# A four-layer graph kernel: the first stage in another VectorE order, tokens kept through the first attention, network and support product in one pipeline

## The chip, the cores and the metric

The kernel runs on one core of a Trainium2 chip. The metric is the device time of one execution in microseconds (us), as the median of several runs. A profile comes from one execution.

In the program, TensorE is `pe` (PE, with its weight loads as PEld), VectorE is `dve` (DVE), ScalarE is `act` (ACT), GpSimd is `pool` (POOL), and SyncE, which issues the DMAs, is `sp` (SP).

## What is computed

There are 2048 tokens of 512 features and one 0/1 adjacency matrix `adj` of 2048x2048. Four layers follow one another, each on the normalised and rectified tokens, each added to them:

```
h = relu(layernorm(x));  x = x + L0(h, adj)
h = relu(layernorm(x));  x = x + L1(h, adj)
h = relu(layernorm(x));  x = x + L2(h, adj)
h = relu(layernorm(x));  x = x + L3(h, adj)

L0: seq = (h @ W_seq) in 16 heads; scores = leaky(a1.seq_i + a2.seq_j);
    attn = softmax(scores + (1 - adj) * -65500); elu((attn @ seq) @ W_out + b_out)
L1: the same kind of attention in 8 heads, elu, then four dense layers
    512 -> 256 -> 128 -> 256 -> 512 with biases, relu after the first three
L2: act_quant(h) @ weight_quant(weight), relu, act_quant again (4 bits),
    then adj @ the result (the "support product" is the first product)
L3: S = D^-1/2 ((A + A^T)/2 + I) D^-1/2 with A = adj; A @ (S @ h)
```

In the kernel L3 is worked as two products with stored matrices: one with the sum of A, its transpose and a diagonal, one with A.

## The kernel before

Tokens are in 16 tiles of 128 rows (`NT`), four tiles to a chunk (`CH`, `NC` = 4 chunks). Each stage is one block in which every engine has its own list of instructions in the order in which the code writes them; semaphores say when one may go on. Nothing but that written order and the waits sets who works when. Tiles for partial results lie in SBUF, and PSUM banks are allotted per stage.

- **The first stage** (`prepare`, L118): the adjacency matrix comes in and is turned tile by tile into a byte matrix `AT8`; the tokens `k.X` come in, are normalised per chunk, and PE makes the values and scores of the 16 heads (L323, `v_ps`). The matrix of weights is first multiplied by the two attention vectors and added up over each head (`weighted` L382, `fold` L389): the first vector's product on DVE, the second's on POOL. POOL later does the same for the second layer's weights (`w1_prod`), and DVE adds those up after tiles 6 and 10. For each tile t, DVE's list has `group` (row counts and score rows out of PSUM, L213, L215), `rowless(t+1)` (`mark`, L207), two `transposed` steps (`AT8`, L222), the additions of `w1_prod` if due, `statistics` (L201) of the next chunk's tiles, and after the second tile of a chunk `norm` of the next (L365 to L377, which waits for ACT's root, L265).
- **Attention 0 and 1** (`attend`): head after head; SP brings the next head's row of scores.
- **The middle stage** (`middle`, L714): the attention result is divided (POOL, `o`, L768), turned (PE, L778) and multiplied by `W_out`; elu, the addition to X (DVE), the norm, and the values of the second layer. It begins by loading `W_out`, `b_out` and X (4 MB) again, since `k.X` is not kept through attention 0, and writes the new X to DRAM (`x1_dram`) by chunks.
- **The network stage** (`finish1`, L986): POOL divides (`m_st`, L1100), DVE adds the mean for rows without neighbours (L1033) and takes the minimum with 0 (L1034), ACT takes the exponential (L1111), DVE adds the two parts (`m_en`, L1041), PE turns (L1153), ACT copies (`m_eT`, L1116). The four dense layers are done for a whole chunk in a row on PE (L1167, L1172, L1177, L1185), with ACT's biases and Relus between (L1123). DVE adds the bias b4 (L1046), then X (L1048). Meanwhile DVE puts the diagonal into the byte matrix `S8` (L1065, L1066), POOL adds `AT8` to it (L1092) and subtracts the marks of rows without neighbours (L1094).
- **The support stage** (`support`, L1193): one norm over all 16 tiles, then per tile: normalise (ACT), cap (DVE), round (POOL and DVE), turn (PE, L1333), copy (ACT), product (PE, L1345), Relu (ACT, L1308), and the second quantisation (DVE, L1250 to L1252). PE first adds up the columns of `S8` (`degree`, L1350).
- **The propagation** (`propagate`, L1366): three rounds of 16 products on PE (L1423); POOL copies for each the column of matrix that PE loads (`col`, L1399), two buffers ahead.

## Time and profile before

| | |
|---|---|
| median of three runs | 1410.91 us (1409.48 to 1411.39) |
| the profiled execution | 1408.6 us; its span 1406.8 us |
| granted clock of PE, mean | 0.959 of full speed |
| busy: PE, DVE, ACT, POOL | 1266.4 (90%), 987.4 (70%), 799.9 (57%), 142.6 us (10%) |
| first stage | 0 to 130.3 us of the span |
| attention 0 | 139.2 to 523.6 |
| middle stage | 523.9 to 677 |
| attention 1 | 686 to 965 |
| network stage | 965.1 to 1076 |
| support stage | 1076.2 to 1121.1 |
| propagation | 1121.4 to 1406.8 |

Times in the rows below count from the start of the span. A row of the timeline gives start, duration, engine, line and operation, output and inputs by name, form, how many instructions the row joins, and in brackets how long the engine was idle before it and what ended that.

### The profile page before, as it was taken

How to read it: one execution, taken by the hardware profiler on the slowest of the kernel's cores; microseconds unless marked ns; L12 is line 12 of the kernel's file. 1: busy time of each engine (PE TensorE's matmuls, PEld its weight loads, DVE VectorE, ACT ScalarE, POOL GpSimd, SP SyncE). 2: the span in 40 equal slices, each digit the busy share in tenths (PEclk: the TensorE clock that was granted, in tenths of full speed). 3: DMA queues.
4: the chain of work that ended last, by engine and by line, in shares of the span. 5: the costliest groups of instructions: out<-in, count | busy, mean ns of one | idle time of the engine just before them, and what ended most of it. 6: DMA issues, size and time to landing. Idle time of an engine off the chain costs nothing. (4 is left out here: it accounts for less than half of the span.)

```text
span 1406.8 us, 42529 instructions
## 1 busy us (share of the span) xinstructions
PE 1266.4 (90%) x19434; PEld 985.1 (70%) x19442; DVE 987.4 (70%) x1275; ACT 799.9 (57%) x746; POOL 142.6 (10%) x140
## 2 busy tenths in 40 slices
PE   4786899999999976999599999994997699999998
PEld 3665899999999973667499999994444244444444
DVE  5766999999999964664699888875796965221111
ACT  3455999999999912554489998941323633000000
POOL 1010000000000001110000000002782211100100
PEclk9998899999999997999899999996998999999999
DMA  9653001010111004100101001005200000000110
GB/s 349 241 154 128 32 33 62 33 63 33 63 39 57 33 23 166 61 31 32 61 34 34 34 34 34 34 4 190 95 1 1 1 0 1 0 0 0 40 42 37
DMA packets 27399, 81.15 MB, mean 58 GB/s; under 512 B 2736, under 2 KB 5680, under 8 KB 22096
## 3 DMA queue, kind: packets, MB, share of 16 engines
q1 hardware_dynamic: 27232, 78.59, 15.6%
q8 instruction: 146, 2.39, 0.7%
q14 instruction: 21, 0.17, 0.0%
HBM read 65.80 MB, written 12.78 MB: 56 GB/s over the span
## 5 line engine op out<-in xcount | busy, mean ns | idle before, releaser
L558 ACT ACTIVATE neg<-abc,bc 128x2048 int8<-128x2048 f32 x282 | 536.8, 1998 | 5.0 <-PEq L420 5.0
L698 PE MATMUL att_ps<-pair,AT 128*128 128x66 f16 x4096 | 370.5, 192 | 12.6 <-DVE neg L615 12.5
L698 PEld LDWEIGHTS att_ps<-pair,AT 128*128 128x128 fp8e4 x4096 | 366.6, 98 | 15.6 <-issue 9.9
L700 PE MATMUL att_ps<-pair,neg 128*128 128x132 f16 x4096 | 371.0, 221 | 0.0
L700 PEld LDWEIGHTS att_ps<-pair,neg 128*128 128x128 fp8e4 x4096 | 368.0, 96 | 0.0
L694 PE MATMUL att_ps<-pair,pos 128*128 128x66 f16 x4096 | 262.9, 193 | 12.7 <-DVE pos L618 10.7
L694 PEld LDWEIGHTS att_ps<-pair,pos 128*128 128x128 fp8e3 (+1 forms) x4096 | 261.0, 97 | 14.2 <-issue 12.8
L694 PE MATMUL att_ps<-pair,neg 128*128 128x66 f16 x4096 | 262.7, 194 | 0.4 <-issue 0.4
L694 PEld LDWEIGHTS att_ps<-pair,neg 128*128 128x128 fp8e3 (+1 forms) x4096 | 261.1, 98 | 0.5 <-issue 0.5
L615 DVE TENSOR_TENSOR neg<-neg,AT 128x2048 int32<-128x2048 int32 (+1 forms) x104 | 220.5, 2121 | 0.3
L605 DVE TENSOR_SCALAR neg<-abc,bc 128x2048 uint8<-128x2048 f32 x102 | 129.3, 1280 | 0.0
L626 DVE TENSOR_TENSOR raw<-att_ps,rc 128x396 f32<-128x396 f32 (+1 forms) x144 | 64.1, 514 | 60.1 <-PE att_ps L694 39.5
L1423 PE MATMUL l_ps<-V,col 128*128 128x512 f16 x448 | 96.9, 379 | 0.0
L1423 PE MATMUL l_ps<-Y,col 128*128 128x512 f16 x448 | 96.9, 379 | 0.0
L1423 PEld LDWEIGHTS l_ps<-V,col 128*128 128x128 fp8e3 x448 | 43.8, 98 | 52.9
L1423 PEld LDWEIGHTS l_ps<-Y,col 128*128 128x128 fp8e4 x448 | 43.8, 98 | 52.9
L1536 DVE SCALAR_TENSOR_TENSOR X<-l_ps,l_fac,X 128x512 f32 x16 | 12.0, 751 | 96.9 <-PE l_ps L1423 86.2
L618 DVE TENSOR_TENSOR pos<-neg,AT 128x2048 int32<-128x2048 int32 (+1 forms) x36 | 74.0, 2055 | 1.2
L323 PE MATMUL v_ps<-w,hT 128*128 128x272 f32 x256 | 67.3, 420 | 6.2 <-DVE w L389 6.2
L768 POOL TENSOR_TENSOR o<-V,den 128x512 f32<-128x512 f32 x16 | 17.8, 1115 | 519.3 <-DVE den L953 442.6
L1477 ACT ACTIVATE Y<-l_z 128x512 f32 x16 | 10.1, 631 | 96.1 <-DVE l_z L1528 96.1
L323 PEld LDWEIGHTS v_ps<-w,hT 128*128 128x128 f32 x256 | 51.5, 207 | 17.3 <-issue 6.6
(213 smaller groups left out, 1550.6 us busy)
## 6 DMA issues: line engine op xcount, KB each, us to landing
abc<-a_dram SPq DMA_DIRECT2D x24, 1024.0 KB, 4.6
X<-in_x SPq DMA_DIRECT2D x8, 1024.0 KB, 13.3
abc<-in_adj SPq DMA_DIRECT2D x8, 1024.0 KB, 9.0
stage<-in_adj SPq DMA_DIRECT2D x8, 1024.0 KB, 6.1
a_dram<-a SPq DMA_DIRECT2D x16, 256.0 KB, 5.5
x_dram<-X SPq DMA_DIRECT2D x4, 1024.0 KB, 5.7
S<-a_dram SPq DMA_DIRECT2D x4, 1024.0 KB, 9.1
X<-x_dram SPq DMA_DIRECT2D x1, 4096.0 KB, 17.4
```

What stands on the lines that cost most here:

```text
L323: last = pe.matmul(psV[s][:, 0:HD + H], hT[t % 3][:, f, :], w[:, f, s, :], start=(f == 0), stop=(f == KT - 1))
L558: last = act.activation(neg[:, c, :].bitcast(I8), abc[h % 2][:], ACT.Sign, bias=k.bc[:, 0, c, h:h + 1])
L605: last = dve.tensor_scalar(neg[:, c, :], abc[h % 2][:], k.bc[:, 1, c, h:h + 1], EDGE, ALU.is_lt, ALU.mult)
L615: dve.tensor_tensor(nb[:, sl], nb[:, sl], at[:, sl], ALU.bitwise_and).then_inc(cut, 1)
L618: dve.tensor_tensor(pos[:].bitcast(I32)[:, sl], nb[:, sl], at[:, sl], ALU.bitwise_xor).then_inc(pos_made, 1)
L626: dve.tensor_tensor(raw[:, ts], ps[:, (BG * h + b) % 8, 0:n * CW_].rearrange("p (t s w) -> p t s w", t=n, s=SLOTS)[:, :, :, 0:W], k.rc[:, ...
L694: last = pe.matmul(ps[:, bank, o + s * WP:o + (s + 1) * WP], m[:, c, cols].bitcast(view), pair[b][:, c, s, l, :], start=first and s == 0 a ...
L698: pe.matmul(ps[:, bank, o:o + 2 * W], k.AT8[:, c, cols].bitcast(FP8), pair[b][:, c, 0].rearrange("p l w -> p (l w)"), start=first, stop=la ...
L700: last = pe.matmul(ps[:, bank, o:o + 4 * W], neg[:, c, cols].bitcast(FP8), pair[b][:, c, 1:3].rearrange("p s l w -> p (s l w)"), start=Fal ...
L768: pool.tensor_tensor(o[t % 2][:].rearrange("p (h d) -> p h d", h=H0), k.V[:, t, :].rearrange("p (h d) -> p h d", h=H0), k.den[:, t, :].uns ...
L1423: last = pe.matmul(ps[:, bank, :], col[s % 2][:, c, :].bitcast(FP8E3 if r == 1 else FP8), moving(c, m), start=(c == 0 and m == 0), stop=(c ...
L1536: dve.scalar_tensor_tensor(x, ps[:, s, :], fac2[:, ds(t + s, 1)], x, ALU.mult, ALU.add).then_inc(taken, 1)
```

## The change

**First stage.** Both products `weighted` are DVE's now, in the order product, fold, product, fold; PE waits for the first half of the weights and then for the second. In DVE's list of a tile, `statistics`, `norm` and the additions of `w1_prod` come first, then `group`, `transposed`, and `rowless(t+1)` last.

```diff
-            pool.wait_ge(wl_in, 64)
-            weighted(pool, prod[1], w, av[:, 1, :]).then_inc(multiplied, 1)
...
-            weighted(dve, prod[0], w, av[:, 0, :]).then_inc(folded, 1)
-            dve.wait_ge(folded, 1)
-            fold(dve, w, H, 0, prod[0]).then_inc(folded, 1)
-            dve.wait_ge(multiplied, 1)
-            fold(dve, w, H, 1, prod[1]).then_inc(folded, 1)
+            for j in range(2):
+                weighted(dve, prod[j], w, av[:, j, :]).then_inc(folded, 1)
+                dve.wait_ge(folded, 2 * j + 1)
+                fold(dve, w, H, j, prod[j]).then_inc(folded, 1)
...
             for t in range(NT):
-                group(t)
-                if t + 1 < NT:
-                    rowless(t + 1)
-                for s in range(2):
-                    transposed(t, s)
-                if t in (6, 10):
...
                 c, s = divmod(t, CH)
                 if c + 1 < NC and s < 2:
                     statistics(CH * (c + 1) + 2 * s)
                     statistics(CH * (c + 1) + 2 * s + 1)
                 if c + 1 < NC and s == 1:
                     norm(c + 1)
+                if t in (6, 10):
...
+                group(t)
+                for s in range(2):
+                    transposed(t, s)
+                if t + 1 < NT:
+                    rowless(t + 1)
```

On DVE, from the weights to the start of the third tile, the list was this (`w` the weights, `V` the room for the product, `rowcnt` the row counts, `arow` the score rows, `mv`, `rv`, `sd`, `rstd` and `nmr` the norm's small tiles):

```order
L382 TENSOR_TENSOR V<-w,av 128x2048
L389 TENSOR_REDUCE w<-V 128x16 x8
L207 SCALAR_TENSOR_TENSOR mark<-rowcnt,ident 128x128
L215 TENSOR_SCALAR empties<-r_ps 128x128
L207 SCALAR_TENSOR_TENSOR mark<-rowcnt,ident 128x128
L222 SCALAR_TENSOR_TENSOR AT<-adj_ps,empties 128x8x128 x2
L201 BN_STATS bn<-X 128x6 x2
L213 COPY arow<-r_ps 16x128
L215 TENSOR_SCALAR empties<-r_ps 128x128
L207 SCALAR_TENSOR_TENSOR mark<-rowcnt,ident 128x128
L222 SCALAR_TENSOR_TENSOR AT<-adj_ps,empties 128x8x128 x2
L201 BN_STATS bn<-X 128x6 x2
```

and is now

```order
L379 TENSOR_TENSOR V<-w,av 128x2048
L386 TENSOR_REDUCE w<-V 128x16 x4
L379 TENSOR_TENSOR V<-w,av 128x2048
L386 TENSOR_REDUCE w<-V 128x16 x4
L205 SCALAR_TENSOR_TENSOR mark<-rowcnt,ident 128x128
L199 BN_STATS bn<-X 128x6 x2
L213 TENSOR_SCALAR empties<-r_ps 128x128
L220 SCALAR_TENSOR_TENSOR AT<-adj_ps,empties 128x8x128 x2
L205 SCALAR_TENSOR_TENSOR mark<-rowcnt,ident 128x128
L199 BN_STATS bn<-X 128x6 x2
L365 BN_AGGR mv<-bn 128x2 x4
L368 TENSOR_SCALAR rv<-mv 128x4
```

The second product stands between two halves of the reductions, and the norm's first steps (the last two rows) come with the second tile, ahead of its `empties` and `AT` and not behind them and a third `mark`.

**Tokens kept.** `k.X` stays in SBUF through attention 0; `W_out` and `b_out` are loaded by SP at the head of attention 0. The middle stage loads no X; it writes X plus the last layer's bias b4, added by POOL (`biased`), tile by tile.

```diff
         def _(sp):
+            if i == 0:
+                sp.dma_start(k.wout[:], k.w_out.rearrange("(k p) n -> p k n", p=P)).then_inc(k.wout_in, 16)
+                sp.dma_start(k.bout[:], k.b_out.unsqueeze(0).to_broadcast([P, D])).then_inc(k.wout_in, 16)
...
+            def biased(t):
+                if t == 0:
+                    pool.wait_ge(b4_in, 16)
+                if t >= 2:
+                    pool.wait_ge(x_out[t % 2], 16 * (t // 2))
+                pool.wait_ge(x_made, t + 1)
+                pool.tensor_tensor(xb[t % 2][:], k.X[:, t, :], b4[:], ALU.add).then_inc(xb_made, 1)
```

**One pipeline.** `finish1` and `support` become one function, `late`, of slots g = -8 to 23. In slot g = 4c + s PE does a part of chunk c's layers, turns tile g+5, and turns and multiplies tiles g-6 and g-7 of the support product; the norm of each chunk is made by itself in the first slot of the next. The division is written in place and ACT makes a Relu beside the exponential. The transposed tiles, the turned and the multiplied support tiles have one PSUM buffer each, the last layer two. The additions to `S8` have left it. The slot lists of PE, DVE, ACT and POOL:

```diff
+            for g in range(-5, SLOTS):
+                c, s = divmod(g, CH)
+                layers = 0 <= c < NC
+                if s == 0 and 1 <= c <= NC:
+                    fourth(c - 1, 1)
+                if layers:
+                    if s < 2:
+                        first(c, s)
+                    elif s == 2:
+                        second(c)
+                    else:
+                        fourth(c, 0)
+                if within(g + 5):
+                    turn(g + 5)
+                if layers and s == 2:
+                    third(c)
+                if within(g - 6):
+                    q_turn(g - 6)
+                if within(g - 7):
+                    product(g - 7)
+                if 1 <= c <= NC and s == 2:
...
+                    for t in range(CH * (c - 1), CH * c):
+                        degree(t)
...
+            for g in range(-7, SLOTS):
+                c, s = divmod(g, CH)
+                if within(g - 6):
+                    integer(g - 6)
+                if within(g + 6):
+                    encode(g + 6)
+                if within(g - 5):
+                    cap(g - 5)
+                if s == CH - 1 and 0 <= c < NC:
+                    out(CH * c)
+                    out(CH * c + 1)
+                if s == 0 and 1 <= c <= NC:
+                    out(g - 2)
+                    out(g - 1)
+                    norm(c - 1)
+                if within(g + 7):
+                    mixed(g + 7)
+                if within(g - 8):
+                    quantised(g - 8)
+                if within(g - 7):
+                    y_cap(g - 7)
...
+            for g in range(-6, SLOTS):
...
+                if within(g + 6):
+                    expo(g + 6)
+                if layers and s == 2:
+                    relus(c, (2,))
+                    if within(g + 5):
+                        encoded(g + 5)
+                if within(g - 5):
+                    normed(g - 5)
+                if s == 0 and 1 <= c <= NC:
+                    root(c - 1)
...
+                    relus(c, ((0,), (1,), (3, 4), ())[s])
+                if within(g + 5) and not (layers and s == 2):
+                    encoded(g + 5)
+                if within(g - 6):
+                    q_copied(g - 6)
...
+                if within(g - 7):
+                    rectified(g - 7)
...
+            for g in range(-8, SLOTS):
+                if within(g + 8):
+                    divided(g + 8)
+                if within(g - 5):
+                    h_round(g - 5)
+                if within(g - 7):
+                    y_round(g - 7)
```

On PE, one chunk of the network stage was this (`m_psT` the turned tile, `m_psM` the layers, `m_psO` the last layer):

```order
L1167 MATMUL m_psM<-m_eT,m_w 128x512 x8
L1153 MATMUL m_psT<-ident,m_en 128x128 x4
L1172 MATMUL m_psM<-m_o,w 128x512 x2
L1153 MATMUL m_psT<-ident,m_en 128x128 x4
L1177 MATMUL m_psM<-m_o,w 128x512 x2
L1153 MATMUL m_psT<-ident,m_en 128x128 x4
L1185 MATMUL m_psO<-w,m_o 128x512 x8
```

and three slots of a chunk are now this (`q_psT`, `q_psS` and `q_psD` the support product's turned tile, its product and the degree):

```order
L1281 MATMUL m_psO<-m_w,m_o 128x512 x4
L1257 MATMUL m_psM<-m_eT,m_w 128x512 x4
L1225 MATMUL m_psT<-ident,m_e 128x128 x4
L1233 MATMUL q_psT<-identb,q_x 128x128 x4
L1241 MATMUL q_psS<-wq,q_T 128x512 x4
L1257 MATMUL m_psM<-m_eT,m_w 128x512 x4
L1225 MATMUL m_psT<-ident,m_e 128x128 x4
L1233 MATMUL q_psT<-identb,q_x 128x128 x4
L1241 MATMUL q_psS<-wq,q_T 128x512 x4
L1265 MATMUL m_psM<-m_o,m_w 128x512 x2
L1225 MATMUL m_psT<-ident,m_e 128x128 x4
L1271 MATMUL m_psM<-m_o,m_w 128x512 x2
```

The layers' parts now alternate with a turn and a support product of tiles that are eleven and twelve behind, and the last layer's second half has moved to the head of the next chunk.

**Propagation.** The diagonal and the additions to `S8` are done here: the diagonal at the head of DVE's list, the additions on POOL between the columns of the first round. The marks are subtracted where the second round's columns are made.

```diff
+            for t in range(NT):
+                columns(0, t, t % 2, k.AT8, t < 2)
+                if t == 0:
+                    pool.wait_ge(diag_made, 2)
+                summed(t)
+            pool.wait_ge(s8_made, NT)
...
+            dve.tensor_scalar(I20[:], k.ident[:], 2 * EDGE, None, ALU.mult).then_inc(diag_made, 1)
+            dve.wait_ge(diag_made, 1)
...
+            dve.tensor_tensor(body, body, I20[:].unsqueeze(1).to_broadcast([P, NT - 1, P]), ALU.max)
+            dve.tensor_tensor(k.S8[:, NT - 1, N - P:N], k.S8[:, NT - 1, N - P:N], I20[:], ALU.max).then_inc(diag_made, 1)
```

## Rows read from the trace of the kernel before

**Rows 1.** Timeline of PE, first stage: the first four value products.

```profile
21.02 5.65 PE L323 MATMUL v_ps<-w,hT 128*128 128x272 f32 x16 [6.20 <-DVE w L389]
...
28.07 3.83 PE L323 MATMUL v_ps<-w,hT 128*128 128x272 f32 x16
...
33.41 3.83 PE L323 MATMUL v_ps<-w,hT 128*128 128x272 f32 x16
...
46.11 5.00 PE L323 MATMUL v_ps<-w,hT 128*128 128x272 f32 x16
```

**Rows 2.** Timeline of DVE, POOL and ACT, first stage.

```profile
11.71 6.67 DVE L382 TENSOR_TENSOR V<-w,av 128x2048 f32<-128x2048 f32 x1 [0.83 <-DMA w<-in_W]
...
18.41 4.83 DVE L389 TENSOR_REDUCE w<-V 128x16 f32<-128x512 f32 x8
...
34.05 4.51 POOL L382 TENSOR_TENSOR w_prod<-w,av 128x2048 f32<-128x2048 f32 x1 [17.82 <-DMA av<-in_a]
...
34.32 4.39 DVE L207 SCALAR_TENSOR_TENSOR mark<-rowcnt,ident 128x128 f32<-128x128 f32 x1 [1.10 <-ACT a L286]
...
42.82 0.21 ACT L265 ACTIVATE sd<-rv 128x4 f32<-128x4 f32 x1 [8.05 <-DVE rv L371]
...
68.60 0.21 ACT L265 ACTIVATE sd<-rv 128x4 f32<-128x4 f32 x1 [3.95 <-DVE rv L371]
...
79.43 3.80 DVE L207 SCALAR_TENSOR_TENSOR mark<-rowcnt,ident 128x128 f32<-128x128 f32 x1 [0.57 <-ACT a L286]
```

**Rows 3.** The page's costliest groups: busy us, mean ns of one, idle before.

```profile
L615 DVE TENSOR_TENSOR neg<-neg,AT 128x2048 int32<-128x2048 int32 (+1 forms) x104 | 220.5, 2121 | 0.3
```

**Rows 4.** Timeline of POOL and PE, start of the middle stage.

```profile
525.72 2.05 POOL L768 TENSOR_TENSOR o<-V,den 128x512 f32<-128x512 f32 x2 [442.63 <-DVE den L953]
...
530.68 1.12 PE L778 MATMUL o_psT<-ident,o 128*128 128x128 f32 x4 [10.78 <-DMA bout<-in_b_out]
```

**Rows 5.** Timeline of PE, network stage: the first layer of chunk 0.

```profile
983.96 8.69 PE L1167 MATMUL m_psM<-m_eT,m_w 128*128 128x512 f32 x16 [4.12 <-DMA b<-in_m_b]
```

**Rows 6.** Windows of network and support stage: length, busy us by engine (instructions), clock.

```profile
965.00:984.00 19.00, 4.24 (x17) 3.04 (x17) 14.52 (x20) 5.31 (x9) 8.53 (x6) 0.50 0.98 333
...
sum 156.20, PE 115.74 PEld 56.62 DVE 129.81 ACT 63.08 POOL 79.90; mean PE 28.94 PEld 14.16 DVE 32.45 ACT 15.77 POOL 19.98
```

**Rows 7.** Timeline of DVE, network stage: one step, without and beside POOL.

```profile
969.68 0.75 DVE L1033 SCALAR_TENSOR_TENSOR m_st<-meanV,ecol,m_st 128x512 f32<-128x512 f32 x1
...
1001.45 1.64 DVE L1033 SCALAR_TENSOR_TENSOR m_st<-meanV,ecol,m_st 128x512 f32<-128x512 f32 x1
```

**Rows 8.** Timeline of PE and DVE, support stage: one tile's turn, product and cap.

```profile
1098.66 0.40 PE L1333 MATMUL q_psT<-identb,q_x 128*128 128x128 bf16 x4 [1.19 <-DVE q_x L1244]
...
1098.89 1.03 PE L1345 MATMUL q_psS<-wq,q_T 128*128 128x512 bf16 x4
...
1101.36 0.48 DVE L1250 TENSOR_SCALAR q_y<-q_y,scal 128x512 f32<-128x512 f32 x1
```

**Rows 9.** Groups of network and support stage: busy us, mean ns of one.

```profile
L1111 ACT ACTIVATE m_e<-m_e 128x512 f32<-128x512 f32 x16 | 10.0, 629 | 45.6 <-DVE m_e L1034 45.6
...
L1048 DVE TENSOR_TENSOR X<-X,m_z 128x512 f32<-128x512 f32 x16 | 17.8, 1115 | 0.6
...
L1034 DVE TENSOR_SCALAR m_e<-m_st 128x512 f32<-128x512 f32 x16 | 15.3, 954 | 0.6
```

**Rows 10.** Timeline of ACT, middle stage: a table load.

```profile
562.85 1.28 ACT L849 ACT_TABLE_LOAD   x1
```

**Rows 11.** Timeline of DVE, PE and POOL, the diagonal and the propagation's first round.

```profile
979.01 2.39 DVE L1065 TENSOR_TENSOR S<-S,I 128x1920 uint8<-128x1920 uint8 x1 [0.53 <-DMA S<-a_dram]
...
981.32 1.12 DVE L1066 TENSOR_TENSOR S<-S,I 128x128 uint8<-128x128 uint8 x1
...
1122.13 18.07 PE L1423 MATMUL l_ps<-Q,col 128*128 128x512 bf16 x81 [3.75 <-POOL col L1399]
...
1129.38 0.62 POOL L1399 COPY col<-AT 128x512 int32 x1 [2.84 <-PE l_ps L1423]
```

More of the change, by code:

```diff
@@ L1285, in _ @@
+            dve.wait_ge(deg_done, NT)
+            dve.scalar_tensor_tensor(k.deg[:], k.rowcnt[:], EDGE_E3 / EDGE, psD[:], ALU.mult, ALU.add)
         @block.scalar
         def _(act):
[L1287 to L1295 removed]
@@ new lines, in relus @@
+            def relus(c, rs):
+                for r in rs:
+                    dst, bias = ((o1[:, 0, :], b1[:, 0:1]), (o1[:, 1, :], b1[:, 1:2]), (o2[:], b2[:]),
+                                 (o3[:, 0, :], b3[:, 0:1]), (o3[:, 1, :], b3[:, 1:2]))[r]
+                    if r >= 3 and c:
+                        act.wait_ge(p_done, CH * c)
+                    act.wait_ge(layer, RELUS * c + r + 1)
+                    act.activation(dst, psM[(r + 1) % 2][:] if r > 1 else psM[r][:], ACT.Relu, bias=bias).then_inc(relu, 1)
@@ L1351, in degree, with first @@
                 last.then_inc(deg_done, 1)
-            pe.wait_ge(ones_set, 1)
-            for t in range(NT):
-                degree(t)
-            turn(0, 0)
-            chunks(pe, chunk)
+            def first(c, r):
+                if r == 0:
+                    pe.wait_ge(eT_made, CH * c + CH)
+                if c:
+                    pe.wait_ge(relu, RELUS * (c - 1) + 4 + r)
+                elif r == 0:
+                    pe.wait_ge(w1_in, 32)
+                for f in range(KT):
+                    last = pe.matmul(psM[r][:], w1[:, f, r * P:(r + 1) * P], eT[c % 2][:, f, :], start=(f == 0), stop=(f == KT - 1))
+                last.then_inc(layer, 1)
@@ new lines, in second, with third @@
+            def second(c):
+                if c == 0:
+                    pe.wait_ge(w_in, 80)
+                pe.wait_ge(relu, RELUS * c + 2)
+                for f in range(2):
+                    last = pe.matmul(psM[1][:], w2[:, f, :], o1[:, f, :], start=(f == 0), stop=(f == 1))
+                last.then_inc(layer, 1)
+            def third(c):
+                pe.wait_ge(relu, RELUS * c + 3)
+                for r in range(2):
+                    pe.matmul(psM[r][:], w3[:, r * P:(r + 1) * P], o2[:], start=True, stop=True).then_inc(layer, 1)
```

523 lines of the change are left out of this document (203 added, 320 removed).

## The prediction

> **What bounds the kernel now.** I read the windows of engine busy time by stage first, then the timeline of each stage that the change touches, in order of time, asking of every idle stretch of TensorE (PE) what ended it. The four stages touched are the first (0 to 130 us), the middle one, the network with the support product, and the propagation. The two attention stages are not touched, apart from two loads that now stand at the head of SP's list in attention 0; SP has nothing else to issue there for a whole head, so I cost them at nothing.
>
> In the first stage the reader is to see the pace and its breaks: the value product of one tile starts 5.34 us after that of the tile before (28.07 to 33.41), but the first has waited 6.20 us for VectorE (DVE), and the fourth starts 12.70 after the third, 7.36 over the pace [rows 1]. Rows 2 show why: one small step of DVE (`mark`, 128x128) takes 4.39 us, because GpSimd (POOL) multiplies two 128x2048 tiles from 34.05 to 38.56 and DVE's step ends only then. The layer norm of the next four tiles stands behind it in DVE's list, and ScalarE (ACT), whose list is as strict, waits 8.05 us for it at the root. The same root waits 3.95 us for the third and, once more, for the fourth group of tiles, and POOL's second product holds a `mark` for 3.80 [rows 2].
>
> In the middle stage PE begins 10.78 us after its last work, when the bias has landed, though the first divided tile could have been there sooner [rows 4]. In the network and support stages (156.2 us) PE is busy for 115.74, DVE for 129.81, ACT for 63.08 and POOL for 79.90 [rows 6]: PE and DVE bound it in turns, and the support product with its short hand-overs leaves PE idle.
>
> **The change, part by part.** A negative number is a gain.
>
> *First stage, start.* The product that POOL took goes to DVE, so DVE's own is no longer beside one of POOL's. It took 6.67 there [rows 2]; an operation of the same 128x2048 size with two 4-byte inputs takes 2.12 where POOL is idle [rows 3]. DVE starts at 11.71 as before, product 2.15, four reductions of 4.83/8 = 0.60 each, 2.4, and once more: the first half of the weights is ready at 16.3, the second at 20.8, against 23.2 before. PE does the first half's matmuls (half of 5.65) between the two, so the second value product moves from 28.07 to about 24.5: −3.5. If PE is as slow in the second as it was in the first (5.65 for 3.83), it is 26.5: −1.6.
>
> *First stage, the norms.* The norm is now called ahead of `group`, `transposed` and `rowless`. If tile 1's value product is at 24.5, its DVE work is done at about 33.2, before POOL's product begins at 34.05; then the break of 7.36 is no longer norm plus block. The `mark` behind it still ends at 38.6, so only 2.0 more is won by the fourth product: it starts at 46.11 − 5.5 = 40.6. For the two later norms ACT's wait of 3.95 becomes one of about 1.5, at the price that DVE itself stops for ACT's root (some 2 us, until ACT has done what stands before it): I take −1.6 each. The block of 3.80 by POOL's second product stays in part; with the norm no longer behind it I take −1.7. Sum: −5.5 − 3.2 − 1.7 = −10.4. If the first norm is itself caught by POOL (second product at 26.5), the first 5.5 shrink to nothing and the rest stays: −4.9. These are the two ends; I take −10.4, since 24.5 follows from the warm rows.
>
> *Tokens kept.* The bias wait ends: POOL's first divided tile is there at 525.72 + 2.05/2 = 526.8, and PE can begin then instead of at 530.68 [rows 4]: −3.9. The reload of 4 MB goes; nothing waited for it. POOL gets 16 additions of X and bias, each about 1.03 (2.05/2), 16.4 in all in a stage of 153 us where it has 16 others of that size: hidden, and if POOL were late, the next thing late would be only the write of x1, for which nobody waits before the network. −3.9, between −3.9 and 0 should another wait take its place at once.
>
> *Network and support product in one pipeline.* The matmuls are the same. What goes is the support stage's own time with PE idle; what comes is a start in which POOL streams 14 divisions back to back, and an end of eight slots for the last tiles.
> Start: before, PE began the first layer at 983.96, having waited 4.12 for a bias [rows 5]. That wait goes, as w1 and b1 are loaded first: 979.8 at best, and with a Relu added to each of four tiles, as wide as the Exp of 0.63 [rows 9], about 983. Against it DVE's step beside POOL takes 1.64 instead of 0.75 [rows 7]; with two such steps a tile takes 1.64 + 0.63 + 0.63 + 1.64 = 4.5 in place of 2.8, and four tiles 6.8 more: 989.8. I take the slow end: POOL runs its first 14 divisions, each 2.05/2 = 1.03 or more [rows 4], in one go beside most of it.
> Sixteen slots: of PE's 115.74 [rows 6], 4.24 were before 984, and six tiles' support parts of 0.40 + 1.03 [rows 8] are left for the end, 8.6: 102.9 remain, 6.4 a slot. Added up by chunks (the first has no support tile in it yet, the last fewer turns) I get 20, 25.6, 28.4 and 26.5, 100.5 together, so the slots end at 1090.3.
> End: the last chunk's outputs and norm 8, then six slots in which one tile goes through DVE, PE, ACT and DVE: from its turn at 1098.66 over the product and ACT's Relu to the end of DVE's 0.48 at 1101.84 are 3.2 [rows 8], with DVE's rounding 3.4; and about 1 at the end: 29.6. Sum: 1119.9, against 1121.1 before: −1.2.
> DVE has 129.81/16 = 8.11 us of work per tile before, of which one 0.95 and one 1.12 go [rows 6, 9]: 6.0 a slot beside 6.3 of PE (100.5/16). With so little between them, and 102.9 by the row, I add 2 us of hand-overs: +0.8 for the whole part. Bounds: −9 (start at 983, no hand-overs: 0.8 − 8.8, and 1 of the end) to +15 (the rival below).
> ACT changes tables for each chunk's root: a load takes 1.28 [rows 10]. ACT has 63.08/16 + 0.63 = 4.6 us of a slot of 6.3, so five loads, 6.4 in all, are hidden; the first layer's Relu stands behind the root, but PE wants its result only two slots on.
> The Trainium skill, "ScalarE: Activation LUTs", section "What ACT_TABLE_LOAD costs", gives each switch 1.28 us and a drain of 1.38 beside it, and its section on table sets wants work batched by set, which speaks against a root in every chunk. Rows 10 agree in the 1.28, but show no drain; by the page's drain alone the sum would be 5 x 1.38 = 6.9 worse if all of it came through, an estimate. It is rival E below, which is priced by rows.
>
> *Propagation.* The addition of the two matrices leaves the network (16 of POOL's operations and a second 16) and is done between the first columns. The diagonal, 2.39 + 1.12 on DVE, is now first; POOL's second column waits for it and for one addition (1.27 and more before), about 0.25 + 3.51 + 1.5 + 0.62 = 5.9 after the start. PE's first product starts at 1122.13 as before, 0.7 in, and takes the 0.62 + 2.84 = 3.46 that lie between two of POOL's columns, so the second began 4.2 in [rows 11]; it will begin some 6.3 in: +2.1. The fifteen others: one copy and one addition, about 2.2, against 3.46, hidden by the two buffers; for the waits of the second round +0.4. Together +2.5, bounds 0 and +6.
>
> Sum: −10.4 − 3.9 + 0.8 + 2.5 = −11.0 against the profiled execution of 1408.6, which is 0.16% under the median of 1410.91. Against the median: 1399.9, so I say 1400.
>
> **The rivals.**
> *A, the norm is caught by POOL.* If PE is slow in its first products, the first stage gains 4.9: 1405. For it: the first product before took 5.65 and the next 3.83 [rows 1]. Against it: DVE is ready 2.4 us earlier.
> *B, all covers hold.* The start of the network is not held up by POOL (−6.8) and the slots need no hand-overs (−2): 1391. For it: POOL loses 32 operations in this stage. Against: POOL's divisions come in one run.
> *C, slower: the slot is set by the chain of DVE and ACT, not by PE.* Every engine's list is fixed per slot; DVE has eight steps that each wait for another engine, with single buffers between PE and ACT. The twelve slots of chunks 1 to 3 then take 8.0 (DVE's 8.11 of before) instead of 6.7 (80.5/12): 12 x 1.3 = +15.6, 1415.6. It decides from DVE's 6.0 plus waits over 6.7 a slot on. For it: DVE was busy for 129.81 of these 156.2 us before [rows 6]. Against: part of that was waiting for POOL, whose 79.90 fall.
> *D, cancelled.* Half of C (+8) with A's first stage: 1411 to 1413, no change. The pipeline would do what it says, but give back what it takes out.
> *E, the table loads come through.* If ACT reaches each root late, so that the load and the Relu behind it hold up PE, five loads of 1.28 are added: +6.4, 1406. For it: ACT's list is strict, and a root waits for a chain on DVE. Against: 1.7 us of ACT's slot are free, and the Relu's result is wanted two slots on. This is the direction in which "ScalarE: Activation LUTs" of the Trainium skill points.
>
> **How the numbers follow.** The forecast has 0.36, A 0.16, B 0.16, E 0.08, C 0.14, D 0.10. About 0.2% (2.8 us) is what a measurement of this kernel can tell from no change. Faster by more: the forecast, A, B and E, 0.76. Same: D, 0.10. Slower: C, 0.14. The range 1388 to 1414 holds the forecast, A, B, E and D; it leaves out most of C above, and about as much below, where B's gains add to more in the first stage.
>
> **What would show it.** First stage: the second value product at 24.5 and the fourth at 40 to 41, the stage's end 10 earlier. If the fourth is at 46 minus 1 or 2, it is A. Middle: PE's first turn at the end of POOL's first tile. Pipeline: the first layer about 24 us after attention 1, slots of 6.5 to 7 with PE waiting little; slots of 8 with DVE busy throughout are C. The stage about 156 long. Propagation: the second product 5.6 us after the first, not 3.5. The forecast is wrong if the pipeline takes 10 us less or more than that, or if the first stage doesn't gain.

## The result and the profile after

The changed kernel takes 1389.97 us (median of four, 1385.48 to 1390.20) against 1411.15 for the kernel before in the same comparison: a ratio of 0.9841, with a 95% interval of 0.9821 to 0.9860. It is 21 us faster; 1400 had been forecast, 11 us faster. The sign was right; the largest part, the pipeline, had been forecast as slightly slower and gained most.

The profiled execution of the changed kernel took 1389.93 us, its span 1388.0, 18.8 less than before. Where the 18.8 lie is read off by the starts of the same events in both timelines:

| stretch | before | after | difference | forecast |
|---|---|---|---|---|
| start to the last turn of scores of the first stage | 127.75 | 122.07 | −5.7 | −10.4 |
| last product of attention 0 to the middle stage's first turn | 10.78 | 7.00 | −3.8 | −3.9 |
| from there to the middle stage's last turn | 144.25 | 142.49 | −1.8 | 0 |
| attention 1 with its factors | 286.28 | 287.85 | +1.6 | 0 |
| last product of attention 1 to the first layer | 22.75 | 26.43 | +3.7 | +5.8 |
| first layer to the propagation's first product | 138.17 | 124.51 | −13.7 | −5.0 |
| from there to the end | 284.67 | 285.49 | +0.8 | +2.5 |

Attention 0 with its factors, between the first two rows, took 392.15 before and 392.16 after. Attention 1 is not touched either. In profiles of kernels that differ elsewhere its length from the first factor to its last product lies between 283.0 and 284.8, and with the kernel before it was 282.88, with the change 284.43; the 1.6 is not put down to the change. The clock granted around the factors was 0.72 in this profile and 0.89 in that of before.

**The first stage**, PE's value products of the first four tiles (the first two rows are the two halves of the first; compare [rows 1]):

```profile
16.62 3.97 PE L320 MATMUL v_ps<-w,hT 128*128 128x272 f32 x8 [1.80 <-ACT hT L276]
21.23 3.99 PE L320 MATMUL v_ps<-w,hT 128*128 128x272 f32 x8 [0.64 <-DVE w L386]
...
26.67 3.83 PE L320 MATMUL v_ps<-w,hT 128*128 128x272 f32 x16
...
32.01 3.83 PE L320 MATMUL v_ps<-w,hT 128*128 128x272 f32 x16
...
45.32 4.02 PE L320 MATMUL v_ps<-w,hT 128*128 128x272 f32 x16
```

The second product comes 1.4 earlier than in [rows 1], but the break before the fourth is 13.3, not smaller than the 12.7 of before. DVE and POOL show why:

```profile
33.57 0.18 DVE L370 RECIPROCAL rstd<-sd 128x4 f32<-128x4 f32 x1 [3.22 <-ACT sd L262]
...
34.17 4.38 DVE L407 TENSOR_SCALAR sd<-sd 128x4 f32<-128x4 f32 x1
...
34.03 4.50 POOL L379 TENSOR_TENSOR wout<-w,rc 128x2048 f32<-128x2048 f32 x1 [32.17 <-DMA rc<-in_a]
```

In [rows 2] a `mark` was held; now it is a step of the norm itself, which has come there after 3.22 us of waiting for ACT's root. That is rival A's mechanism, and in this profile its condition too: the second product is at 26.67, where A had 26.5.

It is not so in every execution. Seven of the runs below have the changed first stage, and in the profiles of six of them the second product is at 24.7. This is one of the six, the run with POOL's divisions held:

```profile
31.62 0.18 DVE L370 RECIPROCAL rstd<-sd 128x4 f32<-128x4 f32 x1 [3.21 <-ACT sd L262]
...
35.67 4.57 DVE L205 SCALAR_TENSOR_TENSOR mark<-rowcnt,ident 128x128 f32<-128x128 f32 x1
...
35.58 4.51 POOL L379 TENSOR_TENSOR wout<-w,rc 128x2048 f32<-128x2048 f32 x1 [33.72 <-DMA rc<-in_a]
...
40.29 0.80 PE L331 MATMUL r_ps<-mark,ones 128*128 128x128 f32 x2 [6.29 <-DVE mark L205]
...
43.44 4.01 PE L320 MATMUL v_ps<-w,hT 128*128 128x272 f32 x16
```

Here the norm is through at 32.8, before POOL's product, which waits longer for its load. POOL then holds a `mark` until 40.2, PE stands 6.29 for it and goes on at a granted clock of 0.50, and the fourth value product is at 43.44: 18.7 after the second, as in the changed kernel's own profile.

**The middle stage** begins when POOL's first divided tile is there, as the prediction had it; in [rows 4] it was a DMA. The second row is PE's wait for the sum over the support weights, and the last, from the profile of before, the same wait there:

```profile
521.23 1.09 PE L789 MATMUL o_psT<-ident,o 128*128 128x128 f32 x4 [7.00 <-POOL o L775]
...
535.40 0.38 PE L836 MATMUL h_psS<-wstat,ones 128*128 128x1 f32 x2 [2.47 <-DVE wstat L937]
```

```profile
546.49 0.38 PE L825 MATMUL h_psS<-wstat,ones 128*128 128x1 f32 x2 [4.02 <-DVE wstat L927]
```

**The pipeline**, by windows (start, layers, end, sum; length, busy us by engine with instructions, granted clock):

```profile
951.60:978.00 26.40, 5.37 (x21) 3.78 (x21) 17.51 (x24) 8.50 (x15) 17.63 (x14) 0.54 0.82 288
978.00:1073.90 95.90, 91.85 (x473) 45.80 (x473) 57.25 (x124) 58.60 (x93) 17.80 (x23) 0.98 0.06 23
1073.90:1102.50 28.60, 15.47 (x117) 6.90 (x116) 15.03 (x41) 11.29 (x18) 8.36 (x12) 0.61 0.00 0
sum 150.90, PE 112.69 PEld 56.47 DVE 89.79 ACT 78.39 POOL 43.79; mean PE 37.56 PEld 18.82 DVE 29.93 ACT 26.13 POOL 14.60
```

Beside [rows 6]: over the layers PE is busy for 91.85 of 95.90, DVE for 57.25, that is 3.6 a slot. So the slots are PE's. In the end stretch the granted clock is 0.61, and a tile's product takes 1.91 where [rows 8] had 1.03:

```profile
1093.93 0.61 PE L1233 MATMUL q_psT<-identb,q_x 128*128 128x128 bf16 x4 [1.64 <-DVE q_x L1096]
1094.34 1.91 PE L1241 MATMUL q_psS<-wq,q_T 128*128 128x512 bf16 x4
...
1102.51 27.73 PE L1388 MATMUL l_ps<-Q,col 128*128 128x512 bf16 x117 [3.53 <-POOL col L1359]
```

At the start DVE runs beside POOL's 14 divisions: a tile takes 3.90 (4.5 had been forecast), with both DVE steps drawn out as in [rows 7], and 2.71 as soon as POOL has stopped, at 974.4:

```profile
960.75 1.09 DVE L1075 SCALAR_TENSOR_TENSOR m_e<-m_e,V 128x512 f32<-128x512 f32 x1 [1.36 <-ACT V L1150]
961.77 1.53 DVE L1070 SCALAR_TENSOR_TENSOR V<-meanV,ecol,V 128x512 f32<-128x512 f32 x1
...
979.05 0.69 DVE L1075 SCALAR_TENSOR_TENSOR m_e<-m_e,V 128x512 f32<-128x512 f32 x1 [1.36 <-ACT V L1150]
979.66 0.75 DVE L1070 SCALAR_TENSOR_TENSOR V<-meanV,ecol,V 128x512 f32<-128x512 f32 x1
```

### The profile page after: what moved, and what is told of

Read it like the earlier page. It is cut to its first block and busy times, and to the rows that moved or that the text cites. A ratio compares the mean times of both kernels' runs of the same rounds, so it can differ in the third digit from the quotient of the medians.

```text
span 1388.0 us, 42433 instructions
## 1 busy us (share of the span) xinstructions
PE 1265.2 (91%) x19442; PEld 985.6 (71%) x19442; DVE 950.1 (68%) x1250; ACT 815.2 (59%) x769; POOL 154.2 (11%) x155
## 5 line engine op out<-in xcount | busy, mean ns | idle before, releaser
L775 POOL TENSOR_TENSOR o<-V,den 128x512 f32<-128x512 f32 x16 | 20.9, 1310 | 446.8 <-DVE den L963 445.6
L797 PE MATMUL o_psO<-wout,o0T 128*128 128x512 f32 x128 | 61.6, 627 | 0.0
```

What stands on the lines that cost most here:

```text
L797: last = pe.matmul(psO[t % 2][:], oT[t % 2][:, f, :], w[:, f, :], start=(f == 0), stop=(f == KT - 1))
```

## The experiments

Twelve kernels were run, all of them edits of the changed kernel. Medians are of four executions (five in the last), and the executions of one kernel lie 1.5 to 7.7 us apart. So a part of a few microseconds is read from the lengths in each run's own trace, beside the median. The intervals of most single edits overlap that of the changed kernel (0.9821 to 0.9860); that of the last run does not.

**One part taken back at a time.** *The whole first stage as before:*

```diff
+            pool.wait_ge(wl_in, 64)
+            weighted(pool, prod[1], w, av[:, 1, :]).then_inc(multiplied, 1)
...
-            for j in range(2):
-                weighted(dve, prod[j], w, av[:, j, :]).then_inc(folded, 1)
```

> The changed kernel with its first stage as before (POOL makes the second product, VectorE's order per tile as before); all else as changed. Theory (the parts add up, each gaining what its own stretch shows: first stage -5.7, middle -5.5, pipeline -10.0, propagation +0.8, attention 1 +1.5): TensorE's first turn of the middle stage comes 5.7 us later (526.9 instead of 521.2), all later stages keep their lengths, and the time is about 1395.5. Rival (what the first stage gains is partly an advantage that later stages would give back, or that the kept weights cost the first stage): less than 3 us more than the changed kernel, 1390 to 1393.

Measured: 1393.52 us (ratio to before 0.9854, 0.9830 to 0.9878). The first stage ends at 128.98 instead of 122.07, so the part is worth 6.9 in the trace. Of that the span shows 4.2, because attention 1 was 1.4 and the middle stage 1.2 shorter in this profile. The middle stage's first turn still waits 7.00, so the parts are separate. The median, 3.6 over the changed kernel's, lies between the theory's 5.5 and the rival's 3 and settles nothing by itself.

*The loads taken back to the start of the middle stage:*

```diff
         def _(sp):
+            sp.dma_start(k.wout[:], k.w_out.rearrange("(k p) n -> p k n", p=P)).then_inc(k.wout_in, 16)
+            sp.dma_start(k.bout[:], k.b_out.unsqueeze(0).to_broadcast([P, D])).then_inc(k.wout_in, 16)
+            for c in range(NC):
+                sp.dma_start(k.X[:, CH * c:CH * c + CH, :], ...).then_inc(x_in[c], 16)
```

> The changed kernel, but W_out, b_out and X are loaded again at the start of the middle stage, as before. The writes of X plus b4 by tiles stay as changed. Theory: the middle stage loses what it had gained, 3.8 us at its first turn and up to 1.7 at the sum over the support weights, whose load now again stands behind 5 MB: about 1395.4, with TensorE's wait for the bias back (10 us). Rival (the first turn alone counts, the sum was late for another reason): +3.8, 1393.8. Rival (the gain came from the writes by tiles, not from the loads): no change, 1390.

Measured: 1394.72 us (0.9876, 0.9859 to 0.9893). PE's wait is back at 10.71, and the stretch from there to the last turn at 144.34 against 142.49: together 5.6. Both parts of the theory hold: the first turn, and 1.9 for the support weights' sum, for whose load DVE and, through it, PE waited (POOL waited for the load of b4):

```profile
537.53 2.29 DVE L940 TENSOR_REDUCE wstat<-abc 128x1 f32<-128x2048 f32 x1 [1.67 <-DMA abc<-in_w]
...
539.88 0.46 PE L838 MATMUL h_psS<-wstat,ones 128*128 128x1 f32 x2 [4.24 <-DVE wstat L940]
```

The writes by tiles are unchanged in this run and gain nothing.

*The old network, support and propagation stages, after the changed rest:*

> The changed kernel's first stage, middle stage and kept tokens with the old network stage, support stage and propagation. The last layer's bias is added twice. Theory: the pipeline is worth 10.0 us of which the propagation gives back 0.8: about 1399.1, with 160.9 us from the last product of attention 1 to the first of the propagation. Rival (the prediction: the pipeline is worth nothing, -0.8 + 2.5 us, and the rest of the gain is chance or attention): 1388 to 1391.

Measured: 1397.76 us (0.9880, 0.9852 to 0.9909). From the last product of attention 1 to the first of the propagation 160.35 against 150.94: the pipeline is worth 9.4 in the trace and 7.8 in the medians. The prediction's "+0.8" falls. The old propagation then took 285.60 from its first product, the new one 285.49: moving the additions to S8 there costs nothing that the traces show. Both begin at a granted clock of 0.50.

*Only VectorE's order per tile taken back, both products staying on VectorE:*

```diff
             for t in range(NT):
+                group(t)
+                if t + 1 < NT:
+                    rowless(t + 1)
+                for s in range(2):
+                    transposed(t, s)
...
-                group(t)
-                for s in range(2):
-                    transposed(t, s)
-                if t + 1 < NT:
-                    rowless(t + 1)
```

> The changed kernel with both products on VectorE but VectorE's order per tile in the first stage as before. Theory: of the first stage's 5.7 us the earlier start gives only the 1.4 that the second value product shows (26.67 for 28.07), the order gives the other 4.3: time about 1394.2, and a small step of VectorE is again held some 4 us by POOL's product ahead of the norm. Rival (the order gives nothing, since POOL's product still catches the norm in the changed kernel): 1390 to 1391.

Measured: 1389.76 us (0.9836, 0.9819 to 0.9852), the first stage's end at 122.03: no difference. The theory falls and the rival holds; all that the first stage gains comes with the product that has gone to DVE. With the old order the first norm loses only 1.45 to POOL, and the fourth value product is at 41.53, 3.8 earlier; but then POOL's second product holds a `mark`, as in [rows 2], and the third chunk's norm puts 8.13 between the turns of two tiles instead of 7.61:

```profile
75.02 4.17 DVE L205 SCALAR_TENSOR_TENSOR mark<-rowcnt,ident 128x128 f32<-128x128 f32 x1 [0.20 <-ACT a L283]
```

**POOL's long product.** *In four pieces:*

```diff
-                weighted(pool, w1_prod, k.w1, av1[:, j, :]).then_inc(w1_multiplied, 1)
+                for f in range(KT):
+                    last = pool.tensor_tensor(w1_prod[:, f, :]..., k.w1[:, f, :, 0:HD], av1[:, j, :]..., ALU.mult)
+                last.then_inc(w1_multiplied, 1)
```

> The changed kernel, with each of POOL's two products of the second layer's weights made in four operations of 128x512 instead of one of 128x2048. Theory (POOL's one long operation holds VectorE for its whole length: 4.38 us on a norm step at 34.17 and 2.00 on a mark at 72.56): VectorE gets in between the pieces, no step is held over 1.2 us, the fourth value product starts at about 42 instead of 45.3 and the first stage ends some 4 us earlier, 118: time about 1386. Rival (the pieces follow each other without a gap, VectorE is held just as long, or the stage is bound elsewhere): no change, 1389 to 1391.

Measured: 1385.36 us (0.9790, 0.9769 to 0.9812). No step is held over 1.2 us, but four are, one after the other, and the norm is as late as before; the fourth value product is at 45.62. In the trace the rival holds there. From the second value product to the stage's end it is 93.2; in the changed kernel it is 95.4, and in the seven other profiles with its first stage 95.2 to 96.2. The shorter hold of the later `mark` (1.21 for 2.00) is part of that. The rest of the median's gain is not explained by the edit.

```profile
34.19 1.19 DVE L408 TENSOR_TENSOR sd<-rstd 128x4 f32<-128x4 f32 x1
35.41 1.20 DVE L409 TENSOR_TENSOR sd<-sd,rv 128x4 f32<-128x4 f32 x1
36.64 1.20 DVE L410 TENSOR_SCALAR sd<-sd 128x4 f32<-128x4 f32 x1
37.87 1.18 DVE L411 TENSOR_TENSOR rstd<-rstd,sd 128x4 f32<-128x4 f32 x1
```

*Held until DVE waits anyway:*

```diff
             for j in range(2):
+                pool.wait_ge(ln, CHUNK_LN * (j + 2) + 1)
                 if j:
                     pool.wait_ge(w1_folded, j)
```

> The changed kernel with POOL's two products of the second layer's weights held until VectorE has begun the norm of the third and of the fourth chunk, where VectorE waits some 3.1 us for ScalarE anyway. Theory (in the changed order the one long POOL operation costs the first stage what the order gains: it holds the first norm for 4.38 us and a mark for 2.00): the fourth value product starts near 41, each later norm is held by some 1.3 us at most, the stretch from the third value product to the end of the stage falls from 95.4 to about 91 to 92, time 1385 to 1386.5. Rival (the order gives nothing because each norm now stops VectorE, POOL or no POOL): the stretch stays at 95, 1388 to 1390.

Measured: 1383.86 us (0.9799, 0.9761 to 0.9837), the stage's end at 117.95. The fourth value product is at 38.10, and the later norm is held for 1.41 after its wait for the root. From the second value product (24.97 here, 26.67 in the changed kernel; the expectation counts it as the third, since the first is in halves) to the end it is 93.0, 2.4 less than 95.4 and 2.2 less than the shortest of the eight profiles without the hold. Of what the fourth product gains some is lost behind it: ACT then stands 4.15 before it can turn the next adjacency rows into bytes. Those come by DMA, and the DMA engines are busy at nine tenths there; that the load is what ACT waits for is argued, not shown, since the trace names no releaser.

```profile
57.40 1.41 DVE L406 TENSOR_TENSOR sd<-rstd 128x4 f32<-128x4 f32 x1
...
38.79 1.91 ACT L284 ACTIVATE a<-stage 128x2048 uint8<-128x2048 f32 x1 [4.15 <-issue]
```

**The pipeline's start.** *POOL's divisions held back:*

```diff
+                if t >= 2:
+                    pool.wait_ge(a_made, t - 1)
                 pool.tensor_tensor(a, a, k.den[:, t, 0:H].unsqueeze(2)..., ALU.mult).then_inc(o_made, 1)
```

> The changed kernel, with POOL's divisions at the start of the pipeline held back: the one of tile t starts only when VectorE's first step of tile t-2 is done. Theory (the prediction's step: VectorE's two steps per tile are slowed by POOL's divisions, 3.90 us a tile at the start against 2.71 once POOL has stopped): the first tiles go through at some 2.8 us each, the first layer starts 4 to 5 us sooner after attention 1 (22 instead of 26.4), time about 1385.5. Rival (the chain of VectorE, ScalarE and back sets the pace and the held divisions come late): no change or 1 to 2 us slower.

Measured: 1383.35 us (0.9793, 0.9765 to 0.9821). The first layer starts 21.68 after attention 1 instead of 26.43, and a tile takes 2.71 from the first on. The theory holds; 1.5 of the 4.7 is given back, since PE's first layer then runs longer (5.72 for 5.06) and the last part is 0.9 longer. The rest of the median's gain is not the edit's: this profile is one of the six with the second product at 24.7, and its first stage ended 1.9 earlier.

```profile
957.61 1.04 POOL L1049 TENSOR_TENSOR V<-V,den 128x512 f32<-128x512 f32 x1 [0.63 <-DVE V L1072]
...
958.89 0.69 DVE L1077 SCALAR_TENSOR_TENSOR m_e<-m_e,V 128x512 f32<-128x512 f32 x1 [1.36 <-ACT V L1152]
959.50 0.75 DVE L1072 SCALAR_TENSOR_TENSOR V<-meanV,ecol,V 128x512 f32<-128x512 f32 x1
```

**The slots.** *No table loads* (`ACT.Copy` for `ACT.Sqrt` in `root`):

> The changed kernel with ScalarE's square root in the pipeline's four chunk norms replaced by a plain copy, so that the third layer's normalised tokens come out otherwise; it takes away the five table loads of 1.28 us. Theory (the loads are hidden, as the prediction's sum has it): no change, 1389 to 1391, chunks of the pipeline as long as before within 0.5 us. Rival E (the loads come through): 5 to 6.4 us faster, 1384, with most of it in the chunks 1 to 3.

Measured: 1387.73 us (0.9820, 0.9801 to 0.9839). From the first layer to the propagation 123.96 instead of 124.51: 0.55 less. Chunk 1 is 23.55 long and was 23.83, chunk 2 25.12 and was 25.11. The loads are hidden; rival E falls. ScalarE had the room for them: over the layers it is busy for 58.60 of 95.90. By the drain that the Trainium skill ("ScalarE: Activation LUTs", "What ACT_TABLE_LOAD costs") adds to each load, the five would have been 13.3 together, an estimate. The trace of the changed kernel agrees in the 1.28 of the load and shows no drain behind it:

```profile
1005.74 1.28 ACT L1148 ACT_TABLE_LOAD   x1
1007.03 0.63 ACT L1148 ACTIVATE m_e<-V 128x512 f32<-128x512 f32 x1
```

*The additions' POOL load put back:*

```diff
+                if 5 <= g < NT:
+                    for r in range(2):
+                        pool.tensor_tensor(spare[:], k.AT8[:, g, :].bitcast(I32), k.E[:].bitcast(I32), ALU.add).then_inc(spare_made, 1)
+                        pool.wait_ge(spare_made, 2 * (g - 5) + r + 1)
```

> The changed kernel with two more POOL operations of 128x512 in each of the pipeline's slots 5 to 15, of the size of the additions to S8 that have left it, writing to a tile that nobody reads. Theory (the slots are TensorE's, and VectorE has only 54 us of work in 92): VectorE's two-input steps get slower again, 1.2 to 1.6 us each, but chunks 2 and 3 stay within 1 us of 25.2 and 24.3; time 1389 to 1392. Rival (as in the prediction's rival C and its 2 us of hand-overs, the slots have no room, and leaving the additions out is what made them fast): chunks 2 and 3 rise to 28 us or more, time over 1396.

Measured: 1388.75 us (0.9845, 0.9807 to 0.9884). It puts back 22 operations; before, there were 32 in this stage. Chunks 1, 2 and 3, and last chunk 2 of the changed kernel:

```profile
997.16:1021.00 23.84, 22.40 (x133) 11.73 (x133) 18.19 (x35) 16.80 (x27) 12.01 (x11) 1.00 0.00 1
1021.00:1048.87 27.87, 25.11 (x148) 12.88 (x148) 21.34 (x41) 17.79 (x27) 17.31 (x17) 1.00 0.01 2
1048.87:1073.10 24.23, 23.35 (x135) 11.43 (x136) 16.68 (x36) 10.97 (x18) 15.86 (x17) 1.00 0.00 0
```

```profile
1024.50:1049.65 25.15, 24.81 (x149) 12.93 (x148) 16.30 (x39) 16.83 (x26) 6.21 (x9) 1.00 0.01 2
```

DVE has more to do (21.34 us in chunk 2, 16.30 without the load) and chunk 2 is 2.8 longer, the others as before. That lies between the two: chunks 1 and 3 take the load in, and the full slots of chunk 2 have room for about half of it. First layer to propagation: 126.63 against 124.51.

**The pipeline's end.** *Idle work for PE, eight and three products of 512 columns:*

```diff
+                if g >= NT and within(g - 7):
+                    for f in range(8 if g == NT else 3):
+                        pe.matmul(psT[:]..., w1[:, f % KT, 0:P], eT[0][:, f % KT, :], start=True, stop=True)
```

> The changed kernel with idle work for TensorE in the pipeline's last slots: eight products of 512 columns after the product of slot 16, three after that of each later slot, into a bank that nobody reads. Theory (the end of the pipeline is long because TensorE stands still 3.84 us for the last norm and then runs at its lower clock: four columns of matmuls in 1.91 instead of 1.03 us, a slot in 3.95 instead of 3.1): the last six products take about 1.0 each, the stage's end from the last layer on is some 4 us shorter, and the propagation's first product too (3.8 instead of 5.9): time about 1384. Rival (the slot is set by the way through VectorE, POOL and ScalarE, the clock is only a sign of the waiting): no change, or slower by the added products, 1390 to 1394.

Measured: 1392.12 us (0.9849, 0.9832 to 0.9867), first layer to propagation 128.50, 4.0 longer. The clock stays at 1.00 and a tile's product takes 1.03, but the idle work is too long: 7.03 in the first gap of 3.84, and 2.74 in each slot, which becomes 3.66. The run says nothing against the theory, since TensorE itself now sets the slot.

*The same with four and one:*

> As the run with idle work for TensorE in the last slots, but less than half of it: four products of 512 columns after the product of slot 16, one after that of each later slot (3.5 and 0.87 us at the higher clock; the larger one was 7.0 in a gap of 3.84). Theory (the clock lengthens the end): products of 1.03, slots of 2.7 to 3.1 instead of 3.95, from the last layer to the propagation's first product 3 to 6 us less than 28.6, time 1384 to 1387. Rival (the way through the other engines sets the slot): slots of 3.6 or more, no gain, 1388 to 1391.

Measured: 1384.48 us (0.9810, 0.9775 to 0.9846), first layer to propagation 120.09, 4.4 shorter; a slot takes 2.89 instead of 3.95. The theory holds. The propagation's first product takes 3.61 and the second now waits 0.77 for POOL's column, the wait that the prediction priced at 2.1:

```profile
1086.50 0.40 PE L1233 MATMUL q_psT<-identb,q_x 128*128 128x128 bf16 x4 [0.78 <-DVE q_x L1096]
1086.73 1.03 PE L1241 MATMUL q_psS<-wq,q_T 128*128 128x512 bf16 x4
1087.59 1.02 PE L1306 MATMUL m_psT<-m_eT,m_w 128*128 128x512 f32 x2
1089.39 0.40 PE L1233 MATMUL q_psT<-identb,q_x 128*128 128x128 bf16 x4 [0.78 <-DVE q_x L1096]
...
1100.45 14.84 PE L1391 MATMUL l_ps<-Q,col 128*128 128x512 bf16 x66 [0.77 <-POOL col L1362]
```

**All together.** The three edits that helped, and in the propagation:

```diff
+            columns(0, 0, 0, k.AT8, True)
             for t in range(NT):
-                columns(0, t, t % 2, k.AT8, t < 2)
+                if t + 1 < NT:
+                    columns(0, t + 1, (t + 1) % 2, k.AT8, t == 0)
```

> The changed kernel with four edits at once: POOL's two products held for the norms, POOL's divisions held back at the pipeline's start, the small idle work for TensorE in the last slots, and in the propagation both of the first round's columns made before the first addition to S8. Theory (the four places are separate, so the gains add: -2.4, -3.2, -5.8 with the propagation's first products, -0.8): 12 us under the changed kernel, 1377 to 1379. Rival (each shortened place uncovers the next wait, such as the load of the adjacency rows in the first stage): half of it, 1383.

Measured: 1373.03 us (1371.36 to 1376.40), a ratio to the kernel before of 0.9717 (0.9699 to 0.9735), where the changed kernel had 0.9841. It beats both. The gains stay: fourth value product at 40.32, first layer 21.68 after attention 1, 120.30 from there to the propagation, whose first products now follow without a wait. That last edit is not shown to gain anything: the propagation began at a granted clock of 0.50 here and took 286.25, while in the run with the small idle work it began at 1.00 and took 284.02, with the wait. The median is 17 under that of the changed kernel, more than the 12 that were added up. In the trace it is 13.7, and 2.4 of that lie in the middle stage and in attention 1, which were not edited. What the other 5 of the median are was not settled; executions of one kernel differ by as much.

## Why the prediction came out too small

Parts that were off in opposite directions met in the sum: the first stage was forecast 4.7 too large, the pipeline 10.8 too small, the middle stage 1.7 too small, the propagation 1.7 too dear. That 1400 came within 10 us of the time is in part luck.

**First stage, start: mechanism right, PE's pace left to chance.** The product on DVE takes 2.29 and four reductions 2.47, as worked out; the second half of the weights is ready at 21.1. By the prediction's own terms, 20.8, half of 5.65 and the 1.4 that lie behind it before, the second product is at 25.0 and not at 24.5. In the profile of the changed kernel the halves took 3.97 and 3.99, and it is at 26.67; in the six other profiles the second half took 2.10, and it is at 24.7. The stage ended at 122.07 in the first case and at 119.9 to 120.9 in the six, against 127.75 and, in the run with the old stage, 128.98: the stage gains 5.7 to 9 us, by which two profiles are compared, and not 10.4. All of it comes with the product that moved (the run with the old order).

**First stage, norms: wrong.** The gain of 2 at the fourth product did not come, whether or not the norm was caught. In the profile of the changed kernel the step that failed is "its DVE work is done at about 33.2, before POOL's product begins": the price of 2 us for "DVE itself stops for ACT's root" was put on the later norms but not on the first, where it is 3.22, and with the second product at 26.67 it carries the norm past 34.03, into POOL's product. That is A. In the six other profiles that step held, and the one behind it failed: "The `mark` behind it still ends at 38.6, so only 2.0 more is won by the fourth product". POOL's own load came 1.5 later there, the `mark` ended at 40.2, and PE, at a granted clock of 0.50 after standing for 6.3, took 3.2 and not 2.0 from there to the value product: 43.4 to 43.5, not 40.6. Why POOL's load lands later in these is not shown. The order as such is worth nothing (1389.76 against 1389.97); it is worth 2.4 in the trace once POOL's product is held.

**Middle stage: right, and 1.8 short.** The first turn came within 0.1 of the forecast. Left out was the sum over the support weights, whose load stood in SP's queue behind 5 MB; taking the loads back brought both waits back.

**The pipeline: sign of the part wrong, by 10.8.** Its start was right in mechanism and 2.1 too dear. Table loads are hidden, as taken. Three steps failed.
- "100.5 by chunks": these are durations of rows added up, but neighbouring rows overlap. In [rows 8] a turn of 0.40 starts 0.23 before the product that follows it. The four chunks took 22.7, 23.8, 25.1 and, to the last layer's end, 24.3, together 95.9. The "102.9 remain" are busy time, which counts an overlap once; there too little was taken off for the end. It took 15.5 of PE's busy time and not 8.6, with products of 1.91 and the columns' sums in it, and the slots were left with 91.85.
- "6.0 a slot" of DVE and the 2 us of hand-overs on it: this spreads 96.7 of DVE's work (129.81 less sixteen times 0.95 and 1.12) over sixteen slots. 89.79 were measured, but 17.5 of them lie in the start and 15.0 in the end, so that the slots have 57.25, 3.6 each; and the diagonal's 3.51, which had moved to the propagation, was left in. POOL's 32 additions are part of it too: with those gone the same step with two inputs takes 0.74 on the mean and not 1.17. The run with 22 such operations put back costs 2.1 us, as much as the allowance, which belonged to a kernel that still had them.
- The end, to the propagation's first product: 28.6 and not 30.6, and 24.0 when idle work kept PE's granted clock at 1.00.

By size, the slots were 6.6 shorter than forecast with their hand-overs (95.9 for 102.5), the start 2.1 and the end 2.0.

The rest is as argued: the support stage's 46 us had PE idle or at the lower clock, and the slots of the network took its products in for 3.9 more than the network alone (95.9 for 92.0).

**Propagation: right in place, too dear.** The second column was ready 5.0 after the start, where 5.9 was forecast, and PE did not wait for it, because its first product ran at the lower clock. +0.8 was measured, and the old propagation in the same surroundings took as long. The 0.8 go with the clock at the start: granted 0.50 in these two (285.49 and 285.60), 1.00 before (284.67) and in the run with the small idle work (284.02).

**The rivals.** A's mechanism happened in the changed kernel's profile, under A's condition; in the six others the fourth product was late without it. C did not: the slots are PE's. E did not. B's first half did not happen either (the start is held up), and yet the part came out as fast as B had it, by the slots.

## What to carry to other kernels

When a stage's work is added up from trace rows, take the distance from the start of one row to the start of the next, not the durations: on PE they overlap. When an engine's busy time is spread over the slots of a new layout, first take out what will lie outside them, and what was waiting for a neighbour that the change removes. And a reordering around one long POOL operation is worth little while that operation's own time is left to a DMA: hold it to a place where VectorE waits anyway.

## What the runs showed of the hardware

- One POOL operation held one VectorE step until it ended, also one with a single input of 128x4 (4.38 us for 0.17, behind a POOL operation of 4.50); cut into four, it held four steps of 1.2 us each. The Trainium skill, "SBUF — State Buffer", section "Who interferes with whom", has a VectorE instruction with one SBUF input not contend with GpSimd outside the two-port modes. Here such a step was held; whether it ran in one of those modes no run shows.
- In the first stage the same code put the second value product at 24.7 to 25.0 in some profiles and at 26.5 to 27.1 in others: the eight products before it took 2.10 or 3.87 to 4.00, at a granted clock that reads 1.00 in both. What decides between them is not shown.
- Work that nobody reads can shorten a stretch: after an idle gap of 3.84 us the end of the pipeline ran at a mean granted clock of 0.61, and a tile's product took 1.91 us; with 3.60 us of matmuls in the gap and 1.02 in each slot it ran at 1.00, the product took 1.03, and the stretch fell from 28.6 to 24.0 us. With eight and three idle products in place of four and one it was 32.5.
